# A graph network's scatter passes: the keys of the one-hots are copied to two PSUM banks when a pass begins and read from there

## The chip, the cores and the metric

The kernel runs on one core of a Trainium2 chip. Its five engines are TensorE (PE, its weight loads shown as PEld), VectorE (DVE), ScalarE (ACT), GpSimd (POOL) and SyncE (SP); each runs its own stream of instructions, and semaphores order them. The metric is the device time of one execution in microseconds; of several runs the median counts. Lower is better.

## The reference

50,000 nodes with 64 features and 50,000 edges (`src`, `dst`, sorted by `dst`). Four graph layers follow each other, each with a layer norm and a ReLU in front and a residual behind. What costs time in all of them is the same pair of operations: take rows of a table by an edge's one end, and add them up by its other end.

```python
def _L0_gnn_ref(x, adj_t, num_layers):          # num_layers 3: two rounds, edges in both directions
    ei = jnp.concatenate([adj_t, adj_t[::-1, :]], axis=1)
    row, col = (ei[0], ei[1])
    ...
    for _ in range(num_layers):
        out_ls.append(cur)
        msg = w[:, None] * cur[row]
        cur = jax.ops.segment_sum(msg, col, num_segments=n)
    return jnp.mean(jnp.stack(out_ls), axis=0)

edge_index = jnp.stack([src, dst])
h = jnp.maximum(_layernorm(x, axis=-1), 0.0)
x = x + _L0_gnn_ref(h, edge_index, 3)
h = jnp.maximum(_layernorm(x, axis=-1), 0.0)
x = x + _L1_gnn_ref(h, src, dst, edge_attr_8, ...)   # p.at[idx_i].add(i2): a message from both ends of each edge
h = jnp.maximum(_layernorm(x, axis=-1), 0.0)
x = x + _L2_gnn_ref(h, edge_index, ...)              # two rounds of segment_sum(h[src], dst)
h = jnp.maximum(_layernorm(x, axis=-1), 0.0)
x = x + _L3_gnn_ref(h, edge_index, ...)              # two rounds of segment_sum(x[col], row)
```

## The kernel before

The program is a row of stages: a preparation that sorts the edges into tables; nine **passes**, each one gather and segment sum; dense stages between them (layer norm, products with the weights); and one edge stage that makes the messages of the second layer. `end_phase` makes all five engines wait for each other at the end of a stage.

Nodes lie as 128 partitions by 392 columns, and `acc` holds 64 numbers for each. Edges are sorted into 392 tiles of 128. A pass runs 784 **steps**, each for one pair of tile and column, in 98 **groups** of 8 (`GS`). For a step, TensorE multiplies a 128 x 128 one-hot (which edge of the tile goes to which partition of the column) with the tile's 128 rows and adds the product to 64 columns of a PSUM bank. `key_s` or `key_d` (128 x 784, in SBUF, made once in the preparation) holds for each step and edge the partition that it goes to, or a number outside 0 to 127 if the edge isn't of the step's column. Passes 0, 2, 4, 7 and 8 use side 0 (`key_s`), the others side 1 (`key_d`).

In a pass each engine has one function:
- `pass_sync` (SP) copies the row numbers of a batch of 8 tiles to a ring of 8 slots, 4 batches ahead, and counts `landed` when a batch's rows are there.
- `pass_gpsimd` (POOL) waits for the row numbers and issues 8 indirect DMAs for a batch (line 707), each of which gathers 128 rows of 64 numbers. A pass has 49 batches, so 392 gathers. Pass 4 has none: its rows lie in order and SP loads them.
- `pass_vector` (DVE) makes the one-hots of a group of 8 steps in one `tensor_tensor` (line 724): `iota16`, 128 numbers read again for each step, against 8 columns of the key, each read 128 times. It has two buffers, so group g waits until group g-2 has been multiplied (`group_done`). Then it waits until the rows and the bank are there, and tells TensorE (`group_ready`).
- `pass_tensor` (PE) runs the 8 matmuls of a group (line 749).
- `pass_scalar` (ACT) copies `acc` to the four PSUM banks 0 to 3 (`seed`, line 760), and back when a bank's 8 columns are done (`take`, line 766).

Passes 0 and 1, and 2 and 3, follow each other without a phase end; the gathers of the second begin while the first is being multiplied. PSUM banks 4 to 7 are used by the preparation, the edge stage and the dense stages, not by the passes. In the edge stage POOL issues the same kind of gather (line 853), while DVE runs a multiplication that reads PSUM and SBUF (line 961), a reduction (line 969) and, on two SBUF tensors, an addition and subtractions (lines 974 and 978).

Of the kernel before, what the change touches and what calls it, by code (L numbers as in the profile page):

```python
# [16 lines left out]
P = 128  # L17
# [11 lines left out]
STEPS = ETILES + COLS  # L29
GS = 8  # L30
# [21 lines left out]
def build_program(nc, x_in, src_in, dst_in, attr_in, consts32, consts16, weights, w2t, iiw,  # L52
# [4 lines left out]
    ds = bass.ds  # L57
# [15 lines left out]
    with ExitStack() as ctx:  # L73
# [3 lines left out]
        def sem(name):  # L77
            return ctx.enter_context(nc.semaphore(name))
# [30 lines left out]
        PS = ctx.enter_context(nc.psum_tensor("PS", [P, 4096], f32))  # L109
# [20 lines left out]
        staged = [sem(f"staged{r}") for r in range(SLOTS_OF_ROWS)]  # L130
        got = [sem(f"got{r}") for r in range(SLOTS_OF_ROWS)]
        read = [sem(f"read{r}") for r in range(SLOTS_OF_ROWS)]
        landed, seeded, taken, group_onehots, group_ready, group_done, banks_open = (
            sem(n) for n in ("landed", "seeded", "taken", "group_onehots", "group_ready", "group_done", "banks_open"))
        ends_staged = sem("ends_staged")
        got_ends = [sem(f"got_ends{h}") for h in range(2)]
        h_sum, h_hi, h_r1, h_mid, h_r2, h_parts = (
# [513 lines left out]
        def opened(q):  # L651
            return sum(p.before is None for p in every[:q.k + 1])
# [3 lines left out]
        def over_batches(e, step, tail=1):  # L656

            for h in range(SLOTS_OF_ROWS):
                step(h, h, 0)
            with e.Fori(1, BATCHES // SLOTS_OF_ROWS - tail + 1) as j:  # L660
                for r in range(SLOTS_OF_ROWS):
                    step(SLOTS_OF_ROWS * j + r, r, j)
            for h in range((BATCHES // SLOTS_OF_ROWS - tail + 1) * SLOTS_OF_ROWS, BATCHES):
                step(h, h % SLOTS_OF_ROWS, h // SLOTS_OF_ROWS)
# [36 lines left out]
        def pass_gpsimd(e, q):  # L701
# [6 lines left out]
                                         in_offset=bass.IndirectOffsetOnAxis(ap=stage[k][:, u:u + 1], axis=0)).then_inc(got[k], 16)  # L708
            over_batches(e, step)

        def over_groups(e, step):

            for g in range(2):
                step(g, g)
            with e.Fori(1, GROUPS_OF_STEPS // 2) as i:
                step(2 * i, 0)
                step(2 * i + 1, 1)

        def pass_vector(e, q):

            def step(g, w):
                if not (isinstance(g, int) and g < 2 and q.k == 0):
                    e.wait_ge(group_done, q.g0 + g - 1)
                nc.vector.tensor_tensor(onehot[w].rearrange("p (u k) -> p u k", u=GS),  # L724
                                        iota16[:, 0:P].unsqueeze(1).to_broadcast([P, GS, P]),
                                        q.key[:, ds(g * GS, GS)].unsqueeze(2).to_broadcast([P, GS, P]),
                                        ALU.is_equal).then_inc(group_onehots, 1)
                batch = e.value_load(step_needs[q.part, ds(g * 2, 1)], min_val=1, max_val=BATCHES)
                e.wait_ge(landed, batch + q.b0)
                e.sem_inc(issuing, 1)  # L730
                chunk = e.value_load(step_needs[q.part, ds(g * 2 + 1, 1)], min_val=1, max_val=CHUNKS)
                e.wait_ge(seeded, chunk + q.c0)
                e.sem_inc(group_ready, 1)  # L733
            over_groups(e, step)

        def pass_tensor(e, q, regs):

            if q.before is None:
                for b in range(BANKS):
                    ins = nc.tensor.matmul(PS[:, b * BANK:(b + 1) * BANK], lower16, iota16[:, 0:BANK], start=True, stop=True)  # L740
                ins.then_inc(banks_open, 1)

            def step(g, w):
                e.load(regs, step_at[q.part, ds(g * 2 * GS, 2 * GS)])
                at = [e.snap(r, min_val=0, max_val=m) for r, m in zip(regs, [ROWS - D] * GS + [BANKS * BANK - D] * GS)]
                e.wait_ge(group_onehots, q.g0 + g + 1)
                e.wait_ge(group_ready, q.g0 + g + 1)
                for u in range(GS):
                    ins = nc.tensor.matmul(PS[:, ds(at[GS + u], D)], onehot[w][:, u * P:(u + 1) * P], rows[:, ds(at[u], D)],  # L749
                                           start=False, stop=True, skip_group_check=True)  # L750
                ins.then_inc(group_done, 1)
            over_groups(e, step)

        def pass_scalar(e, q):

            def bank(b):
                return PS[:, b * BANK:(b + 1) * BANK]

            def seed(n, b):
                e.copy(bank(b), acc[:, ds(n * BANK, BANK)]).then_inc(seeded, 1)  # L760

            def take(n, b):
                done = e.value_load(chunk_done_at[q.part, ds(n, 1)], min_val=1, max_val=GROUPS_OF_STEPS)
                e.wait_ge(group_done, done + q.g0)
                e.sem_inc(issuing, 1)
                e.copy(acc[:, ds(n * BANK, BANK)], bank(b)).then_inc(taken, 1)  # L766

            if q.before is None:
                e.wait_ge(banks_open, opened(q))
            if q.k:  # L770
                e.wait_ge(taken, q.c0)
            for b in range(BANKS):
                seed(b, b)
            with e.Fori(0, (CHUNKS - BANKS) // BANKS) as i:
                for b in range(BANKS):
                    take(BANKS * i + b, b)
                    e.wait_ge(taken, q.c0 + BANKS * i + b + 1)
                    seed(BANKS * (i + 1) + b, b)
            for n in range((CHUNKS - BANKS) // BANKS * BANKS, CHUNKS):
                take(n, n % BANKS)  # L780
                if n + BANKS < CHUNKS:
                    e.wait_ge(taken, q.c0 + n + 1)
                    seed(n + BANKS, n % BANKS)
# [765 lines left out]
        @block.scalar  # L1549
        def _(e):  # L1550
            prep_scalar(e)
            end_phase(e, "act")
            for q in passes[0]:
                pass_scalar(e, q)
            end_phase(e, "act")
            end_phase(e, "act")
            for q in passes[1]:
                pass_scalar(e, q)
            end_phase(e, "act")
            for k in range(2, 7):  # L1560
                dense_scalar(e, phases[k])
                end_phase(e, "act")
                if k == 2:
                    edge_scalar(e)
                for q in passes[k]:
                    pass_scalar(e, q)
                end_phase(e, "act")
# [22 lines left out]
        @block.vector  # L1590
        def _(e):
            prep_vector(e)
            end_phase(e, "dve")
            for q in passes[0]:
                pass_vector(e, q)
            end_phase(e, "dve")
            second_vector(e)
            end_phase(e, "dve")
            for q in passes[1]:
                pass_vector(e, q)  # L1600
            end_phase(e, "dve")
            for k in range(2, 7):
                dense_vector(e, phases[k])
                end_phase(e, "dve")
                if k == 2:
                    edge_vector(e)
                for q in passes[k]:
                    pass_vector(e, q)
                end_phase(e, "dve")
            last_vector(e)  # L1610
# [61 lines left out]
```

## Time and profile before

| what | value |
|---|---|
| median of 3 runs | 8249.01 us (8245.65 to 8267.56) |
| the profiled execution: its time, its span | 8253.91 us, 8252.0 us |
| PE busy | 5147.7 us (62%) |
| PEld busy | 4204.8 us (51%) |
| DVE busy | 3883.4 us (47%) |
| ACT busy | 1884.0 us (23%) |
| POOL busy | 5103.2 us (62%) |
| mean granted TensorE clock | 0.618 |

Busy shares are averages over stages that differ: in the passes POOL and PE work much and DVE little, in the dense stages POOL hardly works. So a stage is read by itself, over its own stretch of time.

### The profile page before, as it was taken

How to read it: one execution, taken by the hardware profiler on the slowest of the kernel's cores; microseconds unless marked ns; L12 is line 12 of the kernel's file. 1: busy time of each engine (PE TensorE's matmuls, PEld its weight loads, DVE VectorE, ACT ScalarE, POOL GpSimd, SP SyncE). 2: the span in 40 equal slices, each digit the busy share in tenths (PEclk: the TensorE clock that was granted, in tenths of full speed). 3: DMA queues.
4: the chain of work that ended last, by engine and by line, in shares of the span. 5: the costliest groups of instructions: out<-in, count | busy, mean ns of one | idle time of the engine just before them, and what ended most of it. 6: DMA issues, size and time to landing. Idle time of an engine off the chain costs nothing. (4 is left out here: it accounts for less than half of the span.)

```text
span 8252.0 us, 119109 instructions
## 1 busy us (share of the span) xinstructions
PE 5147.7 (62%) x24437; PEld 4204.8 (51%) x24438; DVE 3883.4 (47%) x7087; ACT 1884.0 (23%) x4458; POOL 5103.2 (62%) x5002
## 2 busy tenths in 40 slices
PE   5655455466665666669455558966676666666663
PEld 1211111466665666665333338956666655666663
DVE  9988888222223222239567664452232256223225
ACT  6600000010110111115455552241141133112110
POOL 5477777577775777764677770037707733770773
PEclk8766666555555555559776765575585567558555
DMA  0011111111112111114111111131151133111114
GB/s 19 0 37 41 41 39 38 31 24 24 25 25 82 25 25 25 25 32 158 47 38 39 38 39 45 52 106 25 25 191 25 25 100 110 25 25 65 25 25 137
DMA packets 339749, 397.28 MB, mean 48 GB/s; under 512 B 159072, under 2 KB 167008, under 8 KB 339360
## 3 DMA queue, kind: packets, MB, share of 16 engines
q1 hardware_dynamic: 189088, 264.64, 9.7%
q0 software_dynamic: 150528, 131.36, 8.6%
q14 instruction: 110, 0.90, 0.0%
q8 instruction: 23, 0.38, 0.0%
HBM read 211.57 MB, written 182.44 MB: 48 GB/s over the span
## 5 line engine op out<-in xcount | busy, mean ns | idle before, releaser
L749 PE MATMUL PS<-work 128*128 x14112 | 3112.0, 422 | 1484.5 <-DVEq L733 1484.5
L749 PEld LDWEIGHTS PS<-work 128*128 128x128 f32 x14112 | 3040.1, 332 | 1560.2 <-issue 1560.2
L707 POOL DMA_INDIRECT work<-t_g,work x1568 | 1631.3, 1040 | 584.6 <-issue 477.2
L724 DVE TENSOR_TENSOR work<-iota,key_s 128x1024 f32<-128x1024 f16 x490 | 603.5, 1232 | 1865.1 <-issue 1089.8
L707 POOL DMA_INDIRECT work<-t_y,work x784 | 801.5, 1022 | 935.5 <-DMA work<-idx_d 697.2
L724 DVE TENSOR_TENSOR work<-iota,key_d 128x1024 f32<-128x1024 f16 x392 | 483.6, 1234 | 1632.0 <-issue 1078.3
L707 POOL DMA_INDIRECT work<-t_s,work x784 | 797.5, 1017 | 648.1 <-DMA work<-idx_s 409.8
L766 ACT COPY acc<-PS 128x512 f32 x441 | 258.6, 586 | 4028.3 <-PE PS L749 4028.3
L881 PE MATMUL PS<-vmix,work 128*128 128x192 bf16 (+1 forms) x2352 | 498.5, 374 | 356.0 <-ACT work L904 350.2
L546 PE MATMUL PS<-work,upper 128*128 128x392 f16 x782 | 350.0, 448 | 493.1 <-DVE work L411 486.8
L1385 PE MATMUL PS<-w_sb,work 128*128 128x128 f32 x3528 | 465.5, 285 | 155.6 <-ACT work L1439 113.3
L1385 PEld LDWEIGHTS PS<-w_sb,work 128*128 128x128 f32 x3528 | 419.3, 194 | 240.0 <-issue 88.9
L546 PEld LDWEIGHTS PS<-work,upper 128*128 128x128 f16 x782 | 79.1, 101 | 871.0 <-DVE work L411 871.0
L602 POOL DMA_INDIRECT tab_s<-work x392 | 387.0, 987 | 188.1 <-issue 114.2
L881 PEld LDWEIGHTS PS<-vmix,work 128*128 128x128 bf16 x2352 | 280.3, 132 | 432.9 <-ACT work L904 384.6
L602 POOL DMA_INDIRECT tab_d<-work x392 | 397.4, 1014 | 119.5 <-issue 114.6
L853 POOL DMA_INDIRECT work<-t_a,work x392 | 382.2, 975 | 135.2 <-issue 117.0
L969 DVE TENSOR_REDUCE work<-work 128x64 f32<-128x576 f32 x392 | 445.1, 1135 | 32.7 <-ACT work L910 19.0
L853 POOL DMA_INDIRECT work<-t_c,work x392 | 378.5, 965 | 130.0 <-issue 130.0
L411 DVE CUSTOM_DVE_ANT_0 work<-PS,work 128x392 f32<-128x392 f32 x784 | 435.8, 556 | 0.3
L549 PE MATMUL PS<-work,mats 128*128 128x392 f16 x784 | 356.3, 455 | 8.1 <-DVE work L397 8.1
L288 DVE TENSOR_SCALAR work<-iota,acc 128x392 bf16<-128x392 f16 x784 | 340.7, 504 | 4.1 <-PE PS L506 2.6
(186 smaller groups left out, 5035.8 us busy)
## 6 DMA issues: line engine op xcount, KB each, us to landing
r<-work SPq DMA_DIRECT2D x147, 256.0 KB, 2.3
work<-r SPq DMA_DIRECT2D x147, 256.0 KB, 2.7
work<-t_g,work POOLq DMA_INDIRECT x1568, 2.4
t_y<-work SPq DMA_DIRECT2D x98, 256.0 KB, 2.0
t_s<-work SPq DMA_DIRECT2D x98, 256.0 KB, 2.0
work<-in_x SPq DMA_DIRECT2D x49, 256.0 KB
t_g<-work SPq DMA_DIRECT2D x49, 256.0 KB, 2.0
t_g<-work SPq DMA_DIRECT2D x14, 896.0 KB, 5.3
```

What stands on the lines that cost most here:

```text
L288: v.tensor_scalar(oh_m[h][s], iota16[:, 0:COLS], r_m[:, ds(t + s * ETILES, 1)], None, ALU.is_equal).then_inc(deg_oh, 1)
L411: v.tensor_tensor_reduce(picked[s], PS[:, 512 * s:512 * s + COLS], oh_c[s][u], 1.0, 0.0, ALU.mult, ALU.add, posf[:, s * G4 + u:s * G4 + u ...
L546: mm(PS[:, 512 * s:512 * s + COLS], upper16[:, :], oh_c[s][(u - 1) % G4], start=False, stop=False, skip_group_check=True)
L549: mm(PS[:, 512 * s:512 * s + COLS], lower16, oh_c[s][u], start=False, stop=True, skip_group_check=True).then_inc(rk_low, 1)
L602: e.indirect_dma_start(out=tabs[s], out_offset=bass.IndirectOffsetOnAxis(ap=row_i[c][:, s * G4 + u:s * G4 + u + 1], axis=0), in_=pring[s][ ...
L707: e.indirect_dma_start(out=rows[:, (k * BT + u) * D:(k * BT + u + 1) * D], out_offset=None, in_=q.table, in_offset=bass.IndirectOffsetOnAx ...
L724: nc.vector.tensor_tensor(onehot[w].rearrange("p (u k) -> p u k", u=GS), iota16[:, 0:P].unsqueeze(1).to_broadcast([P, GS, P]), q.key[:, ds ...
L749: ins = nc.tensor.matmul(PS[:, ds(at[GS + u], D)], onehot[w][:, u * P:(u + 1) * P], rows[:, ds(at[u], D)], start=False, stop=True, skip_gr ...
L853: e.indirect_dma_start(out=out_[:, u * D:(u + 1) * D], out_offset=None, in_=table, in_offset=bass.IndirectOffsetOnAxis(ap=ends_at[h][:, k: ...
L881: ins = mm(out_, ht_r[par][:, (k // 2) * P:(k // 2 + 1) * P], vmix[:, k, c], start=(k == 0), stop=(k == 2))
L969: v.tensor_reduce(pre_r[slot][:, u * D:(u + 1) * D], zb_r[par].rearrange("p (b c) -> p c b", c=D), AX.X, ALU.add).then_inc(pre_ready, 1)
L1385: ins = mm(MULT[c.h][k][:, g * P:(g + 1) * P], src[:, g * P:(g + 1) * P], W[name], start=not biased, stop=True, skip_group_check=biased)
```

## The change

When a pass begins, ACT copies the 784 columns of the pass's key to PSUM: 512 columns to one bank and 272 to the next (banks 4 and 5 for side 0, banks 6 and 7 for side 1), ahead of the first seeds. A new semaphore `keys_there` counts the passes whose keys lie there; DVE waits for it before the first one-hot of a pass. The one-hots then read their second operand from PSUM. Nothing else differs.

```diff
+        def key_bank(q):
+            return PS[:, 2048 + 1024 * q.side:2048 + 1024 * q.side + STEPS]
...
         def pass_vector(e, q):
+            e.wait_ge(keys_there, q.k + 1)
             def step(g, w):
                 if not (isinstance(g, int) and g < 2 and q.k == 0):
                     e.wait_ge(group_done, q.g0 + g - 1)
                 nc.vector.tensor_tensor(onehot[w].rearrange("p (u k) -> p u k", u=GS),
                                         iota16[:, 0:P].unsqueeze(1).to_broadcast([P, GS, P]),
-                                        q.key[:, ds(g * GS, GS)].unsqueeze(2).to_broadcast([P, GS, P]),
+                                        key_bank(q)[:, ds(g * GS, GS)].unsqueeze(2).to_broadcast([P, GS, P]),
                                         ALU.is_equal).then_inc(group_onehots, 1)
...
         def pass_scalar(e, q):
...
+            for at in (slice(0, 512), slice(512, STEPS)):
+                ins = e.copy(key_bank(q)[:, at], q.key[:, at])
+            ins.then_inc(keys_there, 1)
             def seed(n, b):
```

ACT's stream where pass 0 ends and pass 1 begins, before: the last take of pass 0, and the seeds of pass 1.

```order
L763 TENSOR_LOAD chunk_done_at
L763 ISA x2
L766 COPY acc<-PS 128x512 [waits group_done]
L760 COPY PS<-acc 128x512 [waits taken]
L760 COPY PS<-acc 128x512 x3
```

The same place now (the take is line 776 and the seeds are line 770).

```order
L773 TENSOR_LOAD chunk_done_at
L773 ISA x2
L776 COPY acc<-PS 128x512 [waits group_done]
L766 COPY PS<-key_d 128x512
L766 COPY PS<-key_d 128x272
L770 COPY PS<-acc 128x512 [waits taken]
L770 COPY PS<-acc 128x512 x3
```

Two copies now stand between the last take and the first seed; DVE's first one-hot of pass 1 waits for the second of them.

## Rows read from the trace of the kernel before

**Rows 1.** The page, chain that ended last, by engine and line.
```profile
POOL 10%; issue 4%; PE 3%; DVE 2%; ACT 1%; DMA 0%; DVEq 0%; POOLq 0%; ACTq 0%; SPq 0%
```

**Rows 2.** Stretches of the gathers (eight passes): from:to, length, busy by engine, clock.
```profile
core 0: us, PE busy (x) PEld busy (x) DVE busy (x) ACT busy (x) POOL busy (x), PEclk, DMA share, GB/s
1518.60:2055.50 536.90, 340.09 (x1536) 331.31 (x1536) 117.71 (x96) 55.72 (x97) 417.62 (x392) 0.50 0.13 24
...
sum 4184.10, PE 2734.76 PEld 2664.13 DVE 952.34 ACT 448.95 POOL 3230.10; mean PE 341.84 PEld 333.02 DVE 119.04 ACT 56.12 POOL 403.76
```

**Rows 3.** Line 707: durations (ns min/median/max), and idle time before it (us, times).
```profile
L707 POOL DMA_INDIRECT work<-t_g,work x1568: 940/944/2001, 1518.6 to 3674.1; - x196
...
L707 POOL DMA_INDIRECT work<-t_s,work x784: 940/944/1997, 6924.7 to 8143.5; - x196
...
  issue: 953.8, 3130
```

**Rows 4.** Timeline in pass 0: start, duration, engine, line, [idle before, releaser].
```profile
1805.92 1.23 DVE L724 TENSOR_TENSOR work<-iota,key_s 128x1024 f32<-128x1024 f16 x1 [5.97 <-issue]
...
1805.96 7.09 PE L749 MATMUL PS<-work 128*128 x32 [3.97 <-DVEq L733]
1806.07 1.90 POOL L707 DMA_INDIRECT work<-t_g,work  x1 [0.30 <-issue]
...
1809.52 0.94 POOL L707 DMA_INDIRECT work<-t_g,work  x1 [0.30 <-issue]
1809.78 1.23 DVE L724 TENSOR_TENSOR work<-iota,key_s 128x1024 f32<-128x1024 f16 x1 [2.63 <-PE PS L749]
1810.77 1.05 POOL L707 DMA_INDIRECT work<-t_g,work  x1 [0.30 <-issue]
```

**Rows 5.** Timeline in the edge stage.
```profile
4513.59 0.48 DVE L961 TENSOR_TENSOR work<-PS,basis 128x320 f32<-128x320 f32 x1
...
4513.94 0.94 POOL L853 DMA_INDIRECT work<-t_c,work  x1 [0.30 <-issue]
...
4515.15 0.61 DVE L978 TENSOR_TENSOR work<-work 128x448 f32<-128x448 f32 x1
4515.19 1.40 POOL L853 DMA_INDIRECT work<-t_a,work  x1 [0.30 <-issue]
...
4516.20 1.14 DVE L969 TENSOR_REDUCE work<-work 128x64 f32<-128x576 f32 x1
...
4516.89 0.94 POOL L853 DMA_INDIRECT work<-t_c,work  x1 [0.30 <-issue]
```

**Rows 6.** Groups of instructions by line: count | busy us, mean ns | idle before.
```profile
L969 DVE TENSOR_REDUCE work<-work 128x64 f32<-128x576 f32 x392 | 445.1, 1135 | 32.7 <-ACT work L910 19.0
...
L853 POOL DMA_INDIRECT work<-t_a,work x392 | 382.2, 975 | 135.2 <-issue 117.0 <-ACT work L899 18.1
L853 POOL DMA_INDIRECT work<-t_c,work x392 | 378.5, 965 | 130.0 <-issue 130.0
...
L961 DVE TENSOR_TENSOR work<-PS,basis 128x320 f32<-128x320 f32 x392 | 189.4, 483 | 37.8 <-PE PS L881 37.7
...
L978 DVE TENSOR_TENSOR work<-work 128x448 f32<-128x448 f32 x112 | 69.2, 618 | 1.3 <-ACT work L920 1.3
```

**Rows 7.** Stretches: pass 4 (no gathers), and the edge stage's gathers.
```profile
4994.00:5328.50 334.50, 334.41 (x1568) 334.42 (x1568) 118.80 (x97) 54.76 (x93) 0.00 (x0) 0.50 0.13 36
3952.00:4961.00 1009.00, 520.00 (x3052) 360.29 (x3052) 681.15 (x923) 500.13 (x1847) 759.78 (x784) 0.70 0.16 38
```

**Rows 8.** Timeline at the join of passes 0 and 1.
```profile
2066.52 2.14 ACT L760 COPY PS<-acc 128x512 f32<-128x512 f32 x4
...
2068.32 3.67 PE L749 MATMUL PS<-work 128*128 x16 [2.53 <-DVEq L733]
```

**Rows 9.** Timeline at the start of pass 2.
```profile
2627.22 1.23 DVE L724 TENSOR_TENSOR work<-iota,key_s 128x1024 f32<-128x1024 f16 x1 [6.82 <-SPq L161]
...
2642.19 7.08 PE L749 MATMUL PS<-work 128*128 x32 [13.06 <-DVEq L733]
```

More of the change, by code:

```diff
@@ L132, in build_program @@
         read = [sem(f"read{r}") for r in range(SLOTS_OF_ROWS)]
-        landed, seeded, taken, group_onehots, group_ready, group_done, banks_open = (
-            sem(n) for n in ("landed", "seeded", "taken", "group_onehots", "group_ready", "group_done", "banks_open"))
+        landed, seeded, taken, group_onehots, group_ready, group_done, banks_open, keys_there = (
+            sem(n) for n in ("landed", "seeded", "taken", "group_onehots", "group_ready", "group_done", "banks_open", "keys_there"))
         ends_staged = sem("ends_staged")
```

## The prediction

> **What bounds the kernel now.** I read four views. First the chain of waits that ended last: of what it could follow, POOL's gathers and the "issue" time between instructions are the largest part [rows 1]. That chain is broken off early, so it is only a hint, and the second view tests it: busy time by stretch. I cut the eight passes that gather from their first gather to the end of their last. Together they are 4184.10 us, half of the span, and POOL is busy 3230.10 us of it; PE 2734.76, DVE 952.34 [rows 2]. Third, the gathers' own line: in 3130 of 3136 cases the only idle time before a gather is "issue", 953.8 us in all, 0.305 each, and it is never a wait for another engine [rows 3]. 3230.1 + 953.8 = 4183.9, which is the whole 4184.1. So in these passes POOL runs gather after gather without waiting for anybody, and a pass is as long as its 392 gathers.
>
> The third view says something else. The median gather takes 0.944 us and the longest 2.00 [rows 3]. Had all 3136 taken 0.944 us they would be 2960.4 us; the excess is 3230.1 - 2960.4 = 269.7 us. The fourth view, the timeline, shows what the long ones have beside them [rows 4]. A one-hot runs from 1805.92 to 1807.15. The gather that begins inside it, at 1806.07, takes 1.90 and ends at 1807.97, 0.82 after the one-hot's end. The gather at 1809.52 begins ahead of the next one-hot (1809.78) and takes 0.94, though that one-hot begins while it runs. The gather at 1810.77 begins 0.24 before that one-hot's end (1811.01), takes 1.05 and ends 0.81 after it. So a gather that begins inside a one-hot gets no further than its start until the one-hot is done, and a gather that has begun isn't disturbed.
>
> **Which of DVE's instructions do this.** The edge stage has POOL issuing the same gathers beside other DVE work [rows 5]. At 4515.15 a `tensor_tensor` with both inputs in SBUF (line 978) runs to 4515.76; the gather at 4515.19 takes 1.40 and ends 0.83 after it: the same hold. A gather at 4513.94 begins inside line 961, a `tensor_tensor` with one input in PSUM and one in SBUF (4513.59 to 4514.07), and takes 0.94. One at 4516.89 begins inside line 969, a reduction with one SBUF input, and takes 0.94. These are single cases; the groups say the same of all. Lines 961 and 969 are busy 189.4 + 445.1 = 634.5 us [rows 6] of the 1009 us in which 784 gathers are issued [rows 7], so more than half of the gathers should begin beside one of them. Yet the two gather groups together are 382.2 + 378.5 = 760.7 us [rows 6], only 20.6 over 784 x 0.944 = 740.1. If those two lines held gathers, several hundred would be lengthened. What holds a gather is a DVE instruction with two SBUF inputs, and 112 of these (line 978) are enough for the 20.6.
>
> **The change, part by part.**
>
> *The one-hot's second input moves to PSUM.* It then has one SBUF input, `iota16`, as lines 961 and 969 do, and should hold no gather. What goes is at most the 269.7 us; with the shortest gather, 0.940, for the median, 3136 x 0.004 = 12.5 more. At least nothing goes, or less than nothing, if the hold stays and the one-hot gets longer (below). I take all of it, since line 961 is the nearest row and shows no hold. A pass then is 392 x (0.944 + 0.305) = 489.6 us instead of 4184.1 / 8 = 523.0.
>
> *The one-hot's own duration.* No row reads a repeated PSUM operand of this size. Line 961 takes 483 ns for 320 numbers, line 978 618 for 448 [rows 6], so 1.055 ns for each more. From line 961 this gives 483 + 704 x 1.055 = 1226 ns for 1024 numbers, which is what the one-hot takes from SBUF already (1.23) [rows 4]. So PSUM as such has no price there. From the other side, I allow twice that, 2.45 us. Either is hidden: the 32 records of a batch's two groups take PE 7.09 us [rows 4], 3.55 a group, and the next one-hot is made beside them.
>
> *Is anything late next?* For each batch POOL needs 8 x 1.249 = 10.0 us without the hold, 10.7 now. PE needs 7.09, and pass 4, which has no gathers and where PE is busy throughout, takes 334.5 / 49 = 6.8 us a batch, at the same granted clock of 0.50 of full speed, the lower level [rows 7]. So PE still waits nearly 3 us a batch. Staging of row numbers runs 4 batches ahead. That the DMA side takes a gather each 1.25 us is seen in the edge stage, from 4513.94 to 4515.19 [rows 5]. POOL stays the bound.
>
> *The copies and the new wait.* ACT makes two copies a pass. Four copies of 512 columns take 2.14 us [rows 8], so two take at most 1.07, 9.6 us for nine passes. At a pass that starts after a phase end they lie beside the first gathers: in pass 2 the first one-hot starts at 2627.22 and the first matmuls at 2642.19, because rows have not landed [rows 9]. At the joins of passes 0 and 1, and 2 and 3, they stand between the last take and the seeds, for which PE's first group at 2068.32 waits [rows 8]. Behind DVE's wait for the keys stand the first one-hot and then `group_ready`, so PE starts about 1 us later. POOL doesn't see it: it has a ring of 8 slots, and PE wins 2.9 us back in each batch. Cost nothing; uncovered, 9 x (1.07 + 1.23) = 21 us.
>
> **The sum.** 8253.91 (the profiled execution's time) - 269.7 = 7984.2. That execution is 4.9 us over the median of the runs, 8249.01. For the median this makes 7979, and I say **7980 us**, 3.3% less. Its own range is 7960 to 8005: the 12.5 us below, and 21 for the copies above, with some us for the dense stages.
>
> **A rule against it.** The rows show line 978 and the one-hot, both `tensor_tensor`, each holding a gather to their end [rows 4, 5]. The Trainium skill, "SBUF — State Buffer", section "Who interferes with whom", says otherwise in part: a `tensor_tensor` with two SBUF inputs takes only the read half of the ports that VectorE shares with GpSimd, and writing DMA descriptors is inferred to need the write half, so such gathers should not stall. By that inference the change would bring nothing, 8249, which is in the first rival's chance. The trace disagrees, with 1.90 against 0.94 us; the section's other sentence, that it contends with GpSimd instructions that read SBUF, fits if a gather first reads its row numbers.
>
> **The rivals.**
> 1. *The hold isn't the keys' place* (no change). A one-hot, the start of PE's group and a landing come together at 1805.92 to 1806.07, and the lengthening could come from either of the others, or the one-hot could hold POOL whatever it reads. Then nothing goes: 8249, with uncovered copies 8270. Against it: the second one-hot of the batch has no landing beside it and ends 0.24 into a gather that becomes longer all the same, and line 978 does it in another stage.
> 2. *Half goes*. Gathers fall inside one-hots by a rhythm that is the same in each batch [rows 4]; some of the lengthening may be of another cause, or POOL may meet another limit at 1.25 us over a long run. At half: 8249 - 135 = 8114.
> 3. *Slower: the hold stays and gets longer.* It needs that the repeated read from PSUM is slow and that an instruction with a PSUM input still holds POOL. The hold is 269.7 us for 784 one-hots, and grows at least as the one-hot does. At 2.45 us it doubles: 8249 + 270 = 8519. It decides from 24.7 us (0.3%), so from a one-hot 9% longer, 1.34 us. Line 961 speaks against both halves.
>
> **How the numbers follow.** Forecast 0.87, no change 0.05, half 0.04, slower 0.04. About 0.3% (25 us) is what a measurement of this kernel can tell from none. Forecast and half are faster: 0.91; no change is same: 0.05; slower: 0.04. The range of 7955 to 8030 covers the forecast's own and lets in cases in which up to a fifth of the hold remains (7980 + 50).
>
> **What will show it.** Right: line 707's mean falls from 1.03 to about 0.945 us, its maximum from 2.00 to near 1, no gather beside a one-hot is longer, and the eight stretches come to 490 us each with "issue" still the only idle time before a gather. Right on the one-hot: 1.2 to 1.3 us. Right on the copies: the eight passes' gathers begin as long after the phase's start as now. Wrong: gathers of 1.9 us still there (rival 1 or 3); gathers of 0.94 with new idle time before them, released by staging or PE (a new bound); or a shorter pass and a dense stage that gives it back.

## The result, and the profile after

The changed kernel takes 7993.48 us (median of 8 runs, 7986.34 to 7995.14); the kernel before, run beside it and counted with its earlier runs, 8258.76 us (8245.65 to 8279.43). The ratio is 0.9677, 95% interval 0.9667 to 0.9688. The profiled execution takes 7985.59 us where that of before took 8253.91: 268.3 us less.

The stretches of the eight passes' gathers answer to [rows 2]: from:to, length, busy time (and count) of PE, PEld, DVE, ACT and POOL, granted clock, DMA share, GB/s.

```profile
1518.20:2007.40 489.20, 340.06 (x1536) 331.27 (x1536) 117.26 (x96) 56.03 (x96) 369.87 (x392) 0.50 0.15 27
...
7386.50:7875.70 489.20, 340.03 (x1536) 331.25 (x1536) 117.25 (x96) 55.90 (x97) 369.85 (x392) 0.50 0.15 27
sum 3913.30, PE 2733.95 PEld 2663.66 DVE 942.85 ACT 450.25 POOL 2958.74; mean PE 341.74 PEld 332.96 DVE 117.86 ACT 56.28 POOL 369.84
```

POOL is busy 2958.74 us where it was 3230.10, for the same 3136 gathers, and the stretches are 270.8 us shorter. Before, their lengths differed (536.9 us for the first, 523.0 in the mean); now the first and the last are both 489.2. PE's busy time is unchanged, and so is its granted clock, 0.50 of full speed, the lower of its two levels. All the rest of the span comes to 4070.3 us, where it was 4067.9.

Line 707 answers to [rows 3] (durations in ns min/median/max, then the idle time before it).

```profile
L707 POOL DMA_INDIRECT work<-t_g,work x1568: 940/944/977, 1518.3 to 3522.1; - x196
L707 POOL DMA_INDIRECT work<-t_y,work x784: 939/944/961, 5327.3 to 6484.3; - x196
L707 POOL DMA_INDIRECT work<-t_s,work x784: 940/944/957, 6710.9 to 7874.6; - x196
...
  issue: 953.8, 3130
```

The shortest and the median gather are what they were. The longest fell from 2.00 us to 0.98. The idle time marked "issue" is the same to a tenth of a microsecond: POOL still runs gather after gather, only none is held. Its six waits for row numbers, at passes that start after a phase end, come to 1216.1 us where they were 1214.4.

One batch of pass 0 answers to [rows 4] (start, duration, engine, line).

```profile
1750.25 1.22 DVE L730 TENSOR_TENSOR work<-iota,PS 128x1024 f32<-128x1024 f16 x1 [4.89 <-issue]
...
1750.28 7.09 PE L755 MATMUL PS<-work 128*128 x32 [2.89 <-DVEq L739]
1750.45 0.94 POOL L707 DMA_INDIRECT work<-t_g,work  x1 [0.30 <-issue]
...
1754.11 1.22 DVE L730 TENSOR_TENSOR work<-iota,PS 128x1024 f32<-128x1024 f16 x1 [2.64 <-PE PS L755]
1754.20 0.95 POOL L707 DMA_INDIRECT work<-t_g,work  x1 [0.30 <-issue]
```

Both gathers begin inside a one-hot, 0.20 and 0.09 us behind its start, and take 0.94 and 0.95. Before, one that began 0.15 behind took 1.90 [rows 4]. PE waits 2.89 us for the next batch where it waited 3.97.

These are single cases. Counted over the eight passes, 658 gathers now begin inside a one-hot, and none of them is more than 0.012 us over the median of 0.944. Before, 859 began inside one and 509 of them were lengthened, by 0.53 us in the mean. The other 350 began in the first 0.05 us of the one-hot or in its last 0.16, so not every gather that begins inside a one-hot is held. Between these margins all were held before, and now 279 begin there and none is.

The one-hot's line and the copies of the keys (ns min/median/max):

```profile
L730 DVE TENSOR_TENSOR work<-iota,PS x882: 1220/1222/1223, 1516.7 to 7879.0; 128x1024 f32<-128x1024 f16 x177
```
```profile
L766 ACT COPY PS<-key_s x10: 377/482/590, 1515.7 to 7384.6; 128x512 f32<-128x512 f32 x5, 128x272 f32<-128x272 f32 x5
```

The join of passes 0 and 1, which answers to [rows 8], and the start of pass 2, which answers to [rows 9]:

```profile
2018.01 0.59 ACT L776 COPY acc<-PS 128x512 f32<-128x512 f32 x1 [10.41 <-PE PS L755]
2018.49 0.91 ACT L766 COPY PS<-key_d 128x512 f32<-128x512 f32 x2
...
2019.33 2.15 ACT L770 COPY PS<-acc 128x512 f32<-128x512 f32 x4
...
2021.25 1.11 PE L755 MATMUL PS<-work 128*128 x4 [3.37 <-DVEq L739]
...
2542.24 0.91 ACT L766 COPY PS<-key_s 128x512 f32<-128x512 f32 x2 [34.42 <-SPq L161]
...
2543.25 1.22 DVE L730 TENSOR_TENSOR work<-iota,PS 128x1024 f32<-128x1024 f16 x1 [7.83 <-ACT PS L766]
...
2544.76 0.94 POOL L707 DMA_INDIRECT work<-t_g,work  x1 [48.15 <-DMA work<-idx_s]
```

The last take of pass 0 before the change:

```profile
2065.91 0.59 ACT L766 COPY acc<-PS 128x512 f32<-128x512 f32 x1 [9.87 <-PE PS L749]
```

The two copies take 0.91 us together. From the start of the last take to PE's first group of pass 1 it is now 3.24 us (2018.01 to 2021.25), where before it was 2.41 (2065.91 to 2068.32 [rows 8]): 0.83 more. POOL goes on through it. At the start of pass 2 the copies are done before the first gather begins.

### The profile page after: what moved, and what is told of

The parts are those of the page before. It is cut to its first block and busy times, and to the rows that moved or that the text cites. A ratio compares the mean times of both kernels' runs of the same rounds, so it can differ in the third digit from the quotient of the medians.

```text
span 7983.6 us, 119130 instructions
## 1 busy us (share of the span) xinstructions
PE 5164.8 (65%) x24437; PEld 4211.4 (53%) x24438; DVE 3873.2 (49%) x7087; ACT 1892.5 (24%) x4476; POOL 4837.5 (61%) x5002
## 3 DMA queue, kind: packets, MB, share of 16 engines
q0 software_dynamic: 150528, 131.36, 8.9%
## 5 line engine op out<-in xcount | busy, mean ns | idle before, releaser
L730 DVE TENSOR_TENSOR work<-iota,PS 128x1024 f32<-128x1024 f16 x882 | 1077.2, 1221 | 3236.2 <-issue 1895.3
L707 POOL DMA_INDIRECT work<-t_g,work x1568 | 1479.4, 943 | 583.6 <-issue 477.2
L707 POOL DMA_INDIRECT work<-t_y,work x784 | 739.6, 943 | 935.6 <-DMA work<-idx_d 697.3
L707 POOL DMA_INDIRECT work<-t_s,work x784 | 739.7, 944 | 650.6 <-DMA work<-idx_s 412.3
L506 PE MATMUL PS<-work 128*128 128x392 bf16 x784 | 244.3, 422 | 126.9 <-DVE work L288 93.9
```

Of the source, the lines that this page charges most:

```text
L707: e.indirect_dma_start(out=rows[:, (k * BT + u) * D:(k * BT + u + 1) * D], out_offset=None, in_=q.table, in_offset=bass.IndirectOffsetOnAx ...
```

## The experiments

The theory: a DVE instruction with two inputs in SBUF holds a gather that begins inside it until it is done, and the gather is held because it reads its row numbers first. Its rivals: the gain comes from the copies, the wait or the shift they bring; only the second operand's place counts; DVE's load as such slows POOL; the hold is on writing descriptors.

**The copies without PSUM.**

```diff
         def key_bank(q):
-            return PS[:, 2048 + 1024 * q.side:2048 + 1024 * q.side + STEPS]
+            return key_two
...
+        key_two = work[:, wp:wp + STEPS]
```

(`key_two` is 784 columns of SBUF that are otherwise the edge stage's.)

> The changed kernel, but ACT copies the keys to another place in SBUF instead of PSUM; the copies, the new semaphore and the wait stay. Theory (a one-hot with two SBUF inputs holds a gather that begins inside it): all holds are back, line 707's mean is again about 1.03 us with a maximum of 2.0, time 8250 to 8275. Rival (the gain comes from the copies, the wait or the shift in time that they bring): mean 0.944, about 7990.

Measured 8223.93 us (8211.17 to 8230.61, 5 runs), 0.9961 of before (0.9946 to 0.9975). The holds are back.

```profile
1796.04 1.22 DVE L730 TENSOR_TENSOR work<-iota,work 128x1024 f32<-128x1024 f16 x1 [5.98 <-issue]
...
1796.16 1.91 POOL L707 DMA_INDIRECT work<-t_g,work  x1 [0.30 <-issue]
```

```profile
L707 POOL DMA_INDIRECT work<-t_g,work x1568 | 1606.6, 1025 | 585.0 <-issue 477.2 <-DMA work<-idx_s 107.8
...
L707 POOL DMA_INDIRECT work<-t_s,work x784 | 796.5, 1016 | 650.3 <-DMA work<-idx_s 412.0 <-issue 238.3
L707 POOL DMA_INDIRECT work<-t_y,work x784 | 788.8, 1006 | 942.3 <-DMA work<-idx_d 704.0 <-issue 238.3
```

The second fence groups line 707: count, busy us and mean ns, idle before. The sum is 3191.9, an excess of 231.5 us over 0.944 each, against 269.7 before. So of the 265 us that the change brings, copies and wait alone bring some 30. I had expected 8250 at least, so this was a miss. The excess is 38.2 us smaller, which is more than the whole difference. A gather is held as long as before, 0.54 us in the mean, but fewer are: 433, where it was 509. So what differs is the rhythm in which gathers fall against one-hots; what sets it I did not find out.

**The other operand to PSUM.**

```diff
-                                        iota16[:, 0:P].unsqueeze(1).to_broadcast([P, GS, P]),
-                                        key_bank(q)[:, ds(g * GS, GS)].unsqueeze(2).to_broadcast([P, GS, P]),
+                                        key_bank(q)[:, 0:P].unsqueeze(1).to_broadcast([P, GS, P]),
+                                        q.key[:, ds(g * GS, GS)].unsqueeze(2).to_broadcast([P, GS, P]),
...
-            for at in (slice(0, 512), slice(512, STEPS)):
-                ins = e.copy(key_bank(q)[:, at], q.key[:, at])
-            ins.then_inc(keys_there, 1)
+            e.copy(key_bank(q)[:, 0:P], iota16[:, 0:P]).then_inc(keys_there, 1)
```

> The other operand moves: ACT copies iota's 128 numbers to PSUM when a pass begins, and the one-hots read iota from there and the keys from SBUF. Theory (two SBUF inputs hold, one doesn't, whichever it is): line 707's maximum under 1.0 us, mean 0.944, time about 7990 (7980 to 8000). Rival (only the place of the second operand counts): holds as before the change, 8250. Rival (the keys' repeated SBUF read as such disturbs): 8250 too, or part of it.

Measured 7986.02 us (7980.72 to 7988.19, 4 runs), 0.9676 (0.9660 to 0.9692).

```profile
L707 POOL DMA_INDIRECT work<-t_g,work x1568: 938/944/977, 1514.4 to 3518.1; - x196
```
```profile
1796.27 1.22 DVE L730 TENSOR_TENSOR work<-PS,key_s 128x1024 f32<-128x1024 f32 x1 [4.89 <-issue]
...
1796.53 0.94 POOL L707 DMA_INDIRECT work<-t_g,work  x1 [0.30 <-issue]
```

The keys are read from SBUF as before the change, and no gather is held. What counts is the number of SBUF inputs, not which of the two.

**Each one-hot made twice.** Both kernels put a first one-hot ahead of the changed kernel's own, into the same buffer, with a semaphore between; in one its keys come from SBUF, in the other from PSUM.

```diff
+                nc.vector.tensor_tensor(onehot[w]..., iota16..., q.key[:, ds(g * GS, GS)]..., ALU.is_equal).then_inc(made_once, 1)
+                e.wait_ge(made_once, q.g0 + g + 1)
                 nc.vector.tensor_tensor(onehot[w]..., iota16..., key_bank(q)[:, ds(g * GS, GS)]..., ALU.is_equal).then_inc(group_onehots, 1)
```

> The changed kernel makes each one-hot twice: first with the keys from SBUF, then, behind a semaphore, again with the keys from PSUM. Theory: only the first of the two holds gathers. If gathers began at any point of a first one-hot alike, the mean hold would be 1.22 x 1.22 / (2 x 1.249) = 0.60 us, 470 us for 784; the rhythm before the change gave 0.344, 270 us. So 8180 to 8460. Rival (the holds came from landings or PE's starts that met the one-hots): none, 7990, as in the run with both from PSUM.

> The changed kernel makes each one-hot twice, both times with the keys from PSUM: twice DVE's work and no second SBUF input. Theory: no gather is held (maximum under 1.0 us), and 2 x 1.22 = 2.45 us a group hides beside the group's matmuls (3.55 us): 7985 to 8005. Rival (DVE's load itself, or its writes, slow POOL, or the one-hots come to bound): over 8050.

Measured 8283.56 us with the first from SBUF (8253.56 to 8297.48, 8 runs; 1.0035 of before, 1.0022 to 1.0049) and 7996.97 with both from PSUM (2 runs; 0.9689, 0.9669 to 0.9708). First the one with a first one-hot from SBUF, then the one with none:

```profile
1795.25 1.22 DVE L730 TENSOR_TENSOR work<-iota,key_s 128x1024 f32<-128x1024 f16 x1 [4.59 <-issue]
...
1795.41 1.88 POOL L707 DMA_INDIRECT work<-t_g,work  x1 [0.30 <-issue]
1796.62 1.22 DVE L735 TENSOR_TENSOR work<-iota,PS 128x1024 f32<-128x1024 f16 x1
1797.60 0.94 POOL L707 DMA_INDIRECT work<-t_g,work  x1 [0.30 <-issue]
```
```profile
1791.41 1.22 DVE L730 TENSOR_TENSOR work<-iota,PS 128x1024 f32<-128x1024 f16 x1 [3.60 <-issue]
...
1791.60 0.94 POOL L707 DMA_INDIRECT work<-t_g,work  x1 [0.30 <-issue]
1792.66 1.22 DVE L735 TENSOR_TENSOR work<-iota,PS 128x1024 f32<-128x1024 f16 x1
1792.85 0.94 POOL L707 DMA_INDIRECT work<-t_g,work  x1 [0.31 <-issue]
```

The instruction on the same engine, of the same size and output, a microsecond later, holds nothing once its keys come from PSUM. Over the eight passes, 476 of the 875 gathers that begin inside a first one-hot are lengthened, and of the 778 that begin inside a second one none by more than 0.033 us. Two such one-hots a group cost next to nothing, so DVE's load as such, or its writes, do not slow POOL. The SBUF form costs 8283.56 - 7996.97 = 286.6 us; 8283 lies in the lower half of the 8180 to 8460 that I gave.

**Plain DMAs in place of gathers.** This is the kernel before, with POOL issuing DMAs that take 128 rows in order; its sums are over other rows.

```diff
-                    e.indirect_dma_start(out=rows[...], out_offset=None, in_=q.table,
-                                         in_offset=bass.IndirectOffsetOnAxis(ap=stage[k][:, u:u + 1], axis=0)).then_inc(got[k], 16)
+                    e.dma_start(rows[...], q.table[(k * BT + u) * P:(k * BT + u + 1) * P, :]).then_inc(got[k], 16)
```

> The kernel before, with each gather of the eight passes replaced by a plain DMA that POOL issues: the same 128 rows of 64 numbers in size, rows in order, no list of row numbers in SBUF (so the sums are over other rows). The one-hots keep two SBUF inputs. Theory A (a gather is held because it first reads its row numbers from SBUF): no DMA of line 707 is lengthened by a one-hot; all take the same time. Theory B (it is held because it writes descriptors): those that begin inside a one-hot end about 0.8 us or more behind its end, as before, and durations spread by up to 1.06 us. The time of the whole is whatever a plain DMA's issue takes and tells nothing between them.

Its line 707 (ns min/median/max), and a batch of pass 8:

```profile
L707 POOL DMA_DIRECT2D work<-t_g x1568: 534/534/914, 1518.3 to 2863.0; - x196
L707 POOL DMA_DIRECT2D work<-t_y x784: 534/534/929, 4710.3 to 5516.2; - x196
L707 POOL DMA_DIRECT2D work<-t_s x784: 534/534/551, 5779.6 to 6588.7; - x196
```
```profile
6403.32 4.21 POOL L707 DMA_DIRECT2D work<-t_s  x8 [2.60 <-DMA work<-idx_s]
6404.44 1.22 DVE L724 TENSOR_TENSOR work<-iota,key_s 128x1024 f32<-128x1024 f16 x1 [2.21 <-PE PS L749]
```

Eight DMAs in 4.21 us, 0.526 apart, right through a one-hot of 1.22 us with two SBUF inputs; in passes 7 and 8 the longest of 784 is 0.551. The longer ones of the earlier passes are not the one-hots': over all 3136, those that begin inside one take 0.553 us in the mean and the others 0.548. This is what theory A expected and not what B did: POOL issues these DMAs undisturbed. They go through the same queue as the gathers (the profile lists 150528 packets on `software_dynamic` here and before). But no run shows whether POOL writes descriptors for both kinds in the same way, and a plain DMA differs from a gather in more than the list. That a gather is held while it reads its list in SBUF is therefore the likely reason, and not shown. The time of the one run is 6735.43 us: without the gathers' pace the passes wait for PE, whose part of the chain of waits is now the largest (13%, where POOL had 10% [rows 1]).

**The edge stage, too.** Its sum of gathered rows goes to PSUM banks 0 and 1, so line 978's two subtractions have one SBUF input; the addition keeps two.

```diff
+        end_sum = [PS[:, 512 * k:512 * k + HU * D] for k in range(2)]
...
-                v.tensor_tensor(rows1[slot], rows1[slot], rows2[slot], ALU.add).then_inc(h_sum, 1)
+                v.tensor_tensor(end_sum[slot], rows1[slot], rows2[slot], ALU.add).then_inc(h_sum, 1)
...
-                            rest(k, rows1[h], hparts[h], ENDS_AT[0], h_hi, h_r1)
+                            rest(k, end_sum[h], hparts[h], ENDS_AT[0], h_hi, h_r1)
...
-                            rest(k, rows1[h], hparts[h], ENDS_AT[1], h_mid, h_r2)
+                            rest(k, end_sum[h], hparts[h], ENDS_AT[1], h_mid, h_r2)
```

(ACT's copies read `end_sum` as well.)

> The changed kernel, and the edge stage too: the sum of the two gathered rows is written to PSUM banks 0 and 1, so that the two subtractions of line 978 (112 instructions) read one input from PSUM; the addition (56) keeps two SBUF inputs. Theory: of the 20.6 us by which the edge stage's 784 gathers exceed 0.944 each, the part of line 978, two thirds or more, goes: that stage is 14 to 19 us shorter, and the time 7966 to 7982 against 7990 of the changed kernel. Rival (the edge stage is bound by its chain behind the gathers, not by POOL, or the PSUM reads cost there): no gain, 7985 to 8000.

> The changed kernel once more, beside the edge stage's version on the same chip: 7985 to 8000, and the ratio to the kernel before 0.967 to 0.969.

Measured 7974.00 us (7970.29 to 7981.83, 5 runs; 0.9659 of before, 0.9643 to 0.9674) beside 7988.69 of the changed kernel (7981.60 to 7994.11, 5 runs; 0.9671, 0.9655 to 0.9687). The intervals overlap, so the stage itself is read. First the changed kernel on that chip, then this one:

```profile
L863 POOL DMA_INDIRECT work<-t_a,work x392 | 385.4, 983 | 134.6 <-issue 117.9 <-ACT work L909 16.7
L863 POOL DMA_INDIRECT work<-t_c,work x392 | 375.9, 959 | 129.9 <-issue 129.9
```
```profile
L864 POOL DMA_INDIRECT work<-t_c,work x392 | 376.6, 961 | 130.1 <-issue 130.1
L864 POOL DMA_INDIRECT work<-t_a,work x392 | 370.0, 944 | 134.6 <-issue 111.2 <-ACT work L910 17.9 <-ACT work L931 5.5
```
```profile
4357.07 0.62 DVE L989 TENSOR_TENSOR PS<-PS,work 128x448 f32<-128x448 f32 x1
4357.12 0.94 POOL L864 DMA_INDIRECT work<-t_a,work  x1 [0.30 <-issue]
```

The gathers come to 746.6 us where they were 761.3: 14.7 less, as much as the medians differ. From the first of them to the end of the last it is 995.8 us where it was 1010.4, 14.6 less; 14 to 19 were expected. The gather behind the subtraction's start takes 0.94 where it took 1.40 [rows 5]. What is left over 0.944 each, 6.5 us, lies in one group; the 56 additions still have two SBUF inputs, and 16 gathers that begin inside one are still lengthened. This kernel's median is the lowest of the versions that gather the right rows.

## Why the prediction was right

- **The bound.** The passes' lengths followed the gathers alone: 3913.3 / 8 = 489.2 us each, 489.6 forecast. "Issue" stayed the only idle time inside the passes, 953.8 us.
- **The term that goes.** Forecast 269.7 us, measured 271.4 in POOL's busy time (3230.10 - 2958.74) and 268.3 in the profiled executions. No part of the hold stayed. The controls show that it is the place of one operand that does this, and either one will do. In the edge stage one step of the reading was off: the prediction laid all 20.6 us to line 978. In the same trace the 29 lengthened gathers that begin inside line 978 carry 13.1 us, and 18 that begin inside the addition, line 974, carry 7.7. Both lines have two SBUF inputs, so the rule stands; of the 143 gathers that begin inside line 961 none is lengthened.
- **The one-hot's duration.** The slope from line 978 to 961 gave 1.226 us; it is 1.222. The allowance of 2.45 for a slow repeated read wasn't needed.
- **What is late next.** Nothing: PE waits 2.9 us a batch, as worked out.
- **The copies.** 0.91 us a pass, under the bound of 1.07. I expected PE about 1 us later at the joins; it is 0.83 later at the first, and POOL didn't see it.
- **The sum.** 7984.2 forecast for the profiled execution, 7985.6 measured. For the median, 7980 against 7993; as a ratio, 7980 / 8249.01 = 0.9674 against 0.9677. Most of the difference of 13 us is in the reference: the median of before moved from 8249 to 8259 with more runs.
- **The rivals.** No change and half fell with line 707's maximum. The slower one needed a longer one-hot and a hold beside a PSUM input; both are shown not to be.
- **The rule weighed.** The plain DMAs run 0.526 us apart beside one-hots with two SBUF inputs, and gathers are held. The Trainium skill, "SBUF — State Buffer", section "Who interferes with whom", infers that a `tensor_tensor` doesn't stall the writing of descriptors; the plain DMAs agree, if POOL writes descriptors for them, which no run here shows. So the prediction said too broadly that the trace disagrees: what the runs contradict is that gathers go free, and they leave open whether writing descriptors is held.

## What to carry to other kernels

Compare an instruction's median with its maximum: a group whose longest member is twice the median, on the engine that sets the time, may have a wait inside its busy time that no list of waits shows, as here. Then lay the long members beside what the other engines run, and use the other stages of the same trace as the control (here line 961, which already had the changed form). If the partner is a VectorE instruction with two SBUF inputs and the victim a GpSimd gather, moving either small operand to PSUM took the hold away here at the price of a copy.

## What was not expected

- The total of the holds is a matter of rhythm: 269.7 us before, 231.5 with the keys copied within SBUF, and 251.4 with the one-hot made twice (1611.0 + 801.3 + 799.5 us of line 707, less 2960.4), though each makes 784 one-hots with two SBUF inputs beside the gathers. What differs is how many gathers are held: 509, 433 and 476, each by 0.53 to 0.54 us in the mean.
- The hold goes a little the other way as well: with two SBUF inputs the one-hots took up to 1.300 us, as the line of before shows (ns min/median/max); now none takes over 1.223. All 147 one-hots of before over 1.235 us have a gather that begins between 0.02 us ahead of their start and 0.05 behind it.

```profile
L724 DVE TENSOR_TENSOR work<-iota,key_s x490: 1214/1226/1300, 1516.1 to 8148.0; 128x1024 f32<-128x1024 f16 x164
```

- A second SBUF tensor isn't needed for a hold. In the preparation, line 397 is a `tensor_scalar` that compares one SBUF tensor with one number per partition, also in SBUF, while POOL issues indirect DMAs with row numbers in SBUF, there as scatters (line 602, median 0.969 us). In the trace of before 63 that begin inside line 397 are lengthened, and each ends 0.84 or 0.85 us behind its end. The instruction is short (0.317 us in the median), so they lose 2.6 us in all. No run varied it.

```profile
804.07 0.32 DVE L397 TENSOR_SCALAR work<-iota,acc 128x392 f16<-128x392 f16 x1
804.19 1.05 POOL L602 DMA_INDIRECT tab_d<-work  x1 [0.30 <-issue]
```

- A plain DMA of the same size is issued every 0.526 us, a gather every 1.249. POOL's gathers are still what bounds the eight passes.
